# A four-layer graph network on one core: the second layer (graph attention) rebuilt, with its scores from one product and its ELU split over three engines

**Profile.** One profiled execution on the slowest core, in us unless ns is written; L12 is line 12 of the kernel. 1 busy time (PEld: TensorE's weight loads), 2 busy tenths in 40 slices (PEclk: granted clock), 3 DMA queues, 4 the chain that ended last, 5 costly groups with the idle time before them and its releaser, 6 DMA issues.

```text
span 800.8 us, 23866 instructions
## 1 busy us (share of the span) xinstructions
PE 745.7 (93%) x7065; PEld 683.4 (85%) x7065; DVE 683.5 (85%) x2741; ACT 582.2 (73%) x1864; POOL 490.6 (61%) x615
## 2 busy tenths in 40 slices
PE   4999999998988888896999899999999999999995
PEld 3899999998766666676999789999999999999994
DVE  4688888887899999998999888888888888888873
ACT  2544554554788888775676389999999999999985
POOL 1255545555566666666888477666666666766652
PEclk8999999999999999999999999999999999999999
DMA  6333300000000000000000000000000000000001
GB/s 193 93 92 92 92 0 0 0 0 0 2 1 0 0 0 0 0 1 1 1 0 0 1 16 27 14 26 27 27 27 27 27 26 27 27 14 26 27 28 40
DMA packets 21654, 20.01 MB, mean 25 GB/s; under 512 B 2416, under 2 KB 21616, under 8 KB 21616
## 3 DMA queue, kind: packets, MB, share of 16 engines
q1 hardware_dynamic: 19440, 18.16, 7.4%
q10 hardware_dynamic: 2176, 1.44, 0.6%
HBM read 11.21 MB, written 8.39 MB: 24 GB/s over the span
## 4 chain that ended last, share of the span: by engine, by line
PE 72%; DVE 12%; POOL 9%; issue 4%; ACT 1%; POOLq 0%; DVEq 0%; ACTq 0%
PE bank L365 40%; PE bank L1104 7%; POOL xs L801 5%; PE bank L1096 5%; PE bank L1114 4%; PE bank L417 3%; PE bank L143 3%; PE bank L430 3%; DVE stats L107 3%; PE bank L345 3%; POOL rstd L132 3%; DVE tT L840 2%; PE bank L425 1%; DVE prob L845 1%; DVE prob L830 1%
## 5 line engine op out<-in xcount | busy, mean ns | idle before, releaser
L1173 ACT ACTIVATE prob<-wide,small 128x128 f32<-128x128 f32 x512 | 199.0, 394 | 20.0 <-DVE small L1257 19.9
L1222 POOL TENSOR_TENSOR prob<-prob,small 128x512 f32<-128x512 f32 x128 | 133.3, 1042 | 105.0 <-DVE small L1271 105.0
L132 POOL TENSOR_TENSOR rstd<-vare,mhalf 128x2 f32<-128x2 f32 x128 | 89.0, 695 | 99.5 <-DVE vare L121 99.5
L1257 DVE CUSTOM_DVE_ANT_0 wide<-bank,mbias 128x128 f32<-128x128 f32 x512 | 116.1, 282 | 9.4 <-PE bank L1096 9.4
L107 DVE BATCH_NORM_STATS2 stats<-xs 128x6 f32 (+1 forms) x256 | 95.4, 414 | 8.1 <-DMA xs<-in_x_dram 5.2
L1173 ACT ACTIVATION_READ_ACCUMULATOR prob<-wide,small 128x1 f32 x512 | 98.1, 192 | 0.0
L329 ACT ACTIVATE xn<-xs,shift,rstd 128x256 f32 (+1 forms) x128 | 70.3, 601 | 16.7 <-POOL shift L138 16.7
L1180 ACT COPY probT<-bank 128x512 f32<-128x512 f32 x128 | 72.0, 588 | 7.0 <-PE bank L1104 3.8
L1104 PE MATMUL bank<-ident,prob 128*128 128x128 f32 x512 | 73.8, 276 | 1.8 <-POOL prob L1222 1.8
L1104 PEld LDWEIGHTS bank<-ident,prob 128*128 128x128 f32 x512 | 57.2, 141 | 8.9 <-issue 6.0
L355 PE MATMUL bank<-w,hT 128*128 128x257 f32 x256 | 62.5, 387 | 0.8 <-ACT hT L724 0.8
(11 more groups left out here) (132 smaller groups left out, 1959.6 us busy)
## 6 DMA issues: line engine op xcount, KB each, us to landing
out_dram<-xs SPq DMA_DIRECT2D x32, 256.0 KB, 2.1
xs<-in_x_dram SPq DMA_DIRECT2D x28, 256.0 KB, 2.7
xs<-in_x_dram ACTq DMA_DIRECT2D x1, 768.0 KB, 7.8
xs<-in_x_dram ACTq DMA_DIRECT2D x1, 256.0 KB, 4.4
wq<-in_L_gnn_Wq_dram SPq DMA_DIRECT2D x1, 256.0 KB, 4.1
wk<-in_L_gnn_Wk_dram SPq DMA_DIRECT2D x1, 256.0 KB, 4.8
wv<-in_L_gnn_Wv_dram SPq DMA_DIRECT2D x1, 256.0 KB, 7.4
w<-in_L_gnn_W_dram SPq DMA_DIRECT2D x1, 256.0 KB, 8.0
```

The source lines that it names most:

```text
L132: nc.gpsimd.tensor_tensor(rstd[:, b, :], vare[:, b, :], mhalf[:, :], ALU.pow).then_inc(rstd_ready, 1)
L1173: ins = nc.scalar.activation(prob[:, r, i, :], wide[:, r, i, :], ACT.Exp, bias=nmax[r][:, i:i + 1], scale=-1.0, accum_out=rsum[r][:, i:i + 1])
L1222: nc.gpsimd.tensor_tensor(prob[:, r, :, :], prob[:, r, :, :], rinv[r].unsqueeze(2).to_broadcast([128, QUAD, N]), ALU.mult).then_inc(prob_r ...
L1257: nc.vector.tensor_tensor_reduce(out=wide[:, r, i, :], in0=SS[r][:, i * N:(i + 1) * N], in1=mbias[:, :], scale=-1.0, scalar=3e38, op0=ALU. ...
```

**Timings so far.**

| | before |
|---|---|
| median of 3 executions | 803.56 us (803.3 to 804.53) |
| the profiled execution | 802.62 us, span 800.8 us |
| busy over the span: TensorE, VectorE, ScalarE, GpSimd | 745.7 (93%), 683.5 (85%), 582.2 (73%), 490.6 (61%) us |
| second layer's loop | from about 202 to 363 us of the span |
| GpSimd's root of 128x2 (L132), mean of one | 695 ns, 128 times over all layers |
| ELU's upper branch on VectorE (L836), mean of one in the second layer | 679 ns |

**Reference program.**

```python
def _L1_gnn_ref(x, W, a, beta, mask):
    h = jnp.einsum('bnc,cf->bnf', x, W)
    a1, a2 = (a[:F_, 0], a[F_:, 0])
    s1 = jnp.einsum('bnf,f->bn', h, a1)
    s2 = jnp.einsum('bnf,f->bn', h, a2)
    e = jax.nn.leaky_relu(s1[:, :, None] + s2[:, None, :], negative_slope=0.2)
    e = e * mask[None, :, :]
    att = jax.nn.softmax(e, axis=2)
    h_prime = jnp.einsum('bij,bjf->bif', att, h)
    return jax.nn.elu(h_prime + beta * h)
```

**Change tried.** One product now yields `h` and both scores (columns 256 and 257). TensorE spreads s2 by transposing its column, broadcast over 128 columns. VectorE adds s1 and applies the mask in one instruction from PSUM, then the slope, which may follow a mask of zeros and ones. The beta term moves into the attention: `att = exp * rinv + beta * ident`, so that `attT @ h` already is h' + beta h. The ELU becomes `max(u, 0) + min(exp(u), 1) - 1`: ScalarE takes exp(u) from PSUM, GpSimd limits it to [0, 1] and adds it to `xs`, VectorE adds max(u, 0), and the -1 is folded into the third layer's bias row. The layer norm's input is normalised by GpSimd (`centre`) and the ReLU follows in ScalarE's copy; the layer norm's small arguments are made by two `scalar_tensor_tensor` in every layer. The ELU runs three (ScalarE) and four (GpSimd, VectorE) pairs behind the product, `val` has four buffers, the attention's result three banks, and the loops of the layer are written out without a hardware loop. TensorE's first product of the layer waits for the first layer's last update.

```diff
@@
-        w1 = sb("w1", [128, C, D + 1])
-        wa2 = sb("wa2", [128, C, N])
+        w1 = sb("w1", [128, C, D + 2])
+        beta_ident = sb("beta_ident", [128, N])
@@ root_argument (all layers)
-            nc.vector.tensor_scalar(nmean[:, b, :], mv[:, b, :, 0], -1.0, None, ALU.mult)
-            nc.vector.tensor_scalar(vare[:, b, :], mv[:, b, :, 1], EPS, None, ALU.add).then_inc(stats_ready, 1)
+            mean, var = mv[:, b, :, 0], mv[:, b, :, 1]
+            nc.vector.scalar_tensor_tensor(nmean[:, b, :], mean, -2.0, mean, ALU.mult, ALU.add)
+            nc.vector.scalar_tensor_tensor(vare[:, b, :], var, EPS, var, ALU.add, ALU.max).then_inc(stats_ready, 1)
@@
+                    nc.vector.tensor_scalar(beta_ident[:, :], ident[:, :], beta[:, 0:1], None, ALU.mult)
+                    nc.vector.tensor_scalar(rows[:, 0, :], rows[:, 0, :], -1.0, None, ALU.add).then_inc(c_low, 1)
@@ second layer, TensorE
+            def attend(p):
+                nc.tensor.wait_ge(l1_pt_ready, p + 1)
+                nc.tensor.wait_ge(l1_x_done, since(p - 2))
+                for g in range(2):
+                    ins = nc.tensor.matmul(UU[p % 3][:, g * D:(g + 1) * D], attT[:, g, :], valb[p % 4][:, g, 0:D], start=True, stop=True)
+                ins.then_inc(l1_att_done, 1)
...
                 def spread(p):
+                    pe.wait_ge(val_ready, p + 1)
                     pe.wait_ge(e_ready, since(p))
-                    for c in range(C):
-                        ins = nc.tensor.matmul(EE[:, 0:2 * N], wa2[:, c, :], hT[:, c, :, :].rearrange("p g n -> p (g n)"),
-                                               start=(c == 0), stop=(c == C - 1))
+                    for g in range(2):
+                        ins = nc.tensor.transpose(EE[:, g * N:(g + 1) * N],
+                                                  valb[p % 4][:, g, D + 1:D + 2].to_broadcast([128, N]), ident[:, :])
                     ins.then_inc(e_done, 1)
...
+                def step(p):
                     product(p)
+                    if p >= 2:
+                        turn_prob(p - 2)
+                    if p + 1 < PAIRS:
+                        turn(p + 1)
                     else:
                         gather_nodes(pe, HT, 0, xn, l2_xn_ready).then_inc(l2_yt_done, 1)
+                    spread(p)
+                    if p >= 2:
+                        attend(p - 2)
+
+                pe.wait_ge(l0_x_done, PAIRS)
+                for p in range(PAIRS):
+                    step(p)
@@ second layer, ScalarE
+                def copy_h(p):
+                    act.wait_ge(h_done, p + 1)
+                    act.wait_ge(att_done, since(p - 3))
+                    nc.scalar.copy(valb[p % 4][:, :, :], HG[:, :, 0:D + 2]).then_inc(val_ready, 1)
+
+                def copy_pT(p):
+                    act.wait_ge(pt_done, p + 1)
+                    act.wait_ge(att_done, since(p))
+                    nc.scalar.copy(attT[:, :, :], PT[:, 0:2 * N].rearrange("p (g n) -> p g n", g=2)).then_inc(pt_ready, 1)
...
                 def elu_exp(p):
+                    act.wait_ge(att_done, p + 1)
+                    act.wait_ge(added, since(p - 1))
+                    nc.scalar.activation(exp_u[p % 2][:, :, :].rearrange("p g d -> p (g d)"), UU[p % 3][:, :],
+                                         ACT.Exp).then_inc(eu_ready, 1)
+
+                def step(p):
+                    copy_h(p)
+                    if p >= 2:
+                        copy_pT(p - 2)
+                    if p + 1 < PAIRS:
                         copy_hT(p + 1)
...
+                    if p >= 1:
+                        softmax_exp(p - 1)
+                    if p >= 3:
+                        elu_exp(p - 3)
@@ second layer, GpSimd
                 def add(p):
+                    pool.wait_ge(eu_ready, p + 1)
+                    nc.gpsimd.tensor_scalar(exp_u[p % 2][:, :, :], exp_u[p % 2][:, :, :], 1.0, 0.0, ALU.min, ALU.max).then_inc(clip_ready, 1)
+                    pool.wait_ge(clip_ready, p + 1)
+                    nc.gpsimd.tensor_tensor(x_pair(p), x_pair(p), exp_u[p % 2][:, :, :], ALU.add).then_inc(added, 1)
+
+                for p in range(PAIRS + 1):
+                    if p + 2 < PAIRS:
+                        inverse_root(pool, p + 2, stats_ready, rstd_ready, p % 2)
+                        pool.wait_ge(tr_done, p + 1)
+                        centre(pool, p + 2, p % 2, l1_rstd_ready, l1_xn_ready)
                     else:
+                        root_and_shift(pool, p + 2 - PAIRS, l2_stats_ready, l2_rstd_ready, l2_shift_ready, p % 2)
+                    if p >= 4:
+                        add(p - 4)
@@ second layer, VectorE
+                def mask_max(p):
+                    dve.wait_ge(e_done, p + 1)
+                    dve.wait_ge(val_ready, p + 1)
+                    for g in range(2):
+                        ins = nc.vector.scalar_tensor_tensor(masked_e[:, g, :], EE[:, g * N:(g + 1) * N], valb[p % 4][:, g, D:D + 1],
+                                                             adj_sb[:, :], ALU.add, ALU.mult)
+                    ins.then_inc(e_ready, 1)
+                    dve.wait_ge(e_ready, p + 1)
+                    dve.wait_ge(exp_ready, since(p))
+                    nc.vector.scalar_tensor_tensor(leaky_e[:, :, :], masked_e[:, :, :], ALPHA, masked_e[:, :, :], ALU.mult,
+                                                   ALU.max).then_inc(leaky_ready, 1)
+                    dve.wait_ge(leaky_ready, p + 1)
+                    nc.vector.tensor_reduce(nmax, leaky_e[:, :, :], AX_X, ALU.max, negate=True).then_inc(nmax_ready, 1)
+
+                def inverse(p):
+                    dve.wait_ge(exp_ready, p + 1)
                     nc.vector.reciprocal(rinv, rsum).then_inc(rinv_ready, 1)
 
+                def attention(p):
                     dve.wait_ge(rinv_ready, p + 1)
+                    dve.wait_ge(pt_done, since(p))
+                    for g in range(2):
+                        ins = nc.vector.scalar_tensor_tensor(att[:, g, :], exp_e[:, g, :], rinv[:, g:g + 1], beta_ident[:, :],
+                                                             ALU.mult, ALU.add)
+                    ins.then_inc(prob_ready, 1)
+
+                def elu(p):
+                    dve.wait_ge(added, p + 1)
+                    nc.vector.scalar_tensor_tensor(x_pair(p), UU[p % 3][:, :].rearrange("p (g d) -> p g d", g=2), 0.0, x_pair(p),
+                                                   ALU.max, ALU.add).then_inc(x_done, 1)
+
+                def step(p):
...
+                    if p >= 1:
+                        mask_max(p - 1)
+                    dve.wait_ge(freed, when)
+                    moments(dve, ahead, step_sem, (p + 1) % 2)
+                    mean_variance(dve, ahead, step_sem, (p + 1) % 2)
+                    root_argument(dve, ahead, step_sem, ready_sem, (p + 1) % 2)
+                    if p >= 1:
+                        inverse(p - 1)
+                        attention(p - 1)
+                    if p >= 4:
+                        elu(p - 4)
```

More of the change, by code:

```diff
@@ L35, in sem @@
             return ctx.enter_context(nc.semaphore(name))
-        bank = [ctx.enter_context(nc.psum_tensor(f"bank{i}", [128, 512], F32)) for i in range(8)]
+        banks = ctx.enter_context(nc.psum_tensor("bank", [128, 8, 512], F32))
+        bank = [banks[:, i, :] for i in range(8)]
         xs = sb("xs", [128, GRAPHS, D])
@@ L74, in gnn_stack_kernel @@
         tT = sb("tT", [128, C, 2, N])
-        val = sb("val", [128, 2, D + 1])
-        val1 = sb("val1", [128, 2, D + 1])
+        valb = [sb(f"val{b}", [128, 2, D + 2]) for b in range(4)]
+        val = valb[0]
+        leaky_e = sb("leaky_e", [128, 2, N])
+        masked_e = sb("masked_e", [128, 2, N])
+        exp_e = sb("exp_e", [128, 2, N])
+        att = sb("att", [128, 2, N])
+        attT = sb("attT", [128, 2, N])
+        exp_u = [sb(f"exp_u{b}", [128, 2, D]) for b in range(2)]
         relm = sb("relm", [128, 2, N])
@@ L510, in _ @@
                 act.wait_ge(rel_done, PAIRS)
-                nc.scalar.copy(hT_flat, HT[:, :]).then_inc(l1_hT_ready, 1)
-                relu_norm(act, 1, 1, xn, l1_shift_ready).then_inc(l1_xn_ready, 1)
+                nc.scalar.activation(hT_flat, HT[:, :], ACT.Relu).then_inc(l1_hT_ready, 1)
             @block.gpsimd
@@ L546, in _ @@
                     relation_low(p)
-                    root_and_shift(pool, n, l1_stats_ready, l1_rstd_ready, l1_shift_ready, n % 2)
+                    if n > 0:
+                        inverse_root(pool, n - 1, l1_stats_ready, l1_rstd_ready, (n - 1) % 2)
+                        if n == 1:
+                            pool.wait_ge(tr_done, PAIRS)
+                        centre(pool, n - 1, (n - 1) % 2, l1_rstd_ready, l1_xn_ready)
                 inverse_norm(PAIRS - 1)
@@ L639, in gnn_stack_kernel @@
[L639 to L652, removed]
-            nmax, rsum, rinv = small[:, 0:2], small[:, 2:4], small[:, 4:6]
```

(152 more changed lines are left out.)

82 lines of the change are left out of this document (5 added, 77 removed).

**Predicted.** VectorE was taken to bound the second layer: 3.9 us of work plus 0.8 of stalls, 4.7 a pair. Saving 14 us over 31 pairs, less 1 to 2 at the ends, led to about 791; predicted 790 us, range 775 to 804.

**Effect.** Run time went down by 2.6%.

The changed kernel took 783.59 us (median of 4 executions, 783.5 to 784.32), the kernel before 804.04 us beside it. The ratio is 0.9744, with a 95% interval of 0.9726 to 0.9763: about 20.5 us less.

A forecast was written before the change was run, and what follows sets the result against it.

The forecast's parts named there:

- VectorE sets the pace: Second layer: VectorE, busy 151.12 of 155 us, was taken to bound the loop, about 5.15 us a pair before the change.
- The wait inside the limit: Second layer, VectorE's old ELU limit: averages 1319 ns but took 0.43 us with GpSimd idle, so part is waiting.
- VectorE's own work, 3.9 us a pair: Second layer after the change: VectorE's work without stalls, estimated from durations of like shapes at 3.9 us a pair.
- The waits of two-input instructions, 0.8 us a pair: Second layer, VectorE's slope, root's arguments and attention: stalls beside a nearly full GpSimd, 0.8 us a pair.
- GpSimd near 4.2 us with little idle time: Second layer: GpSimd's root, two centring halves, limit and addition grow to near 4.2 us a pair, little idle.
- 1 to 2 us given back at the ends: Second layer's ends: a later first product and a deeper drain give back 1 to 2 us.
- The other side: Second layer: two-input instructions wait out most of a GpSimd instruction, GpSimd waits in turn; 5.4 us a pair, 812 us; slower 0.12.
- the loop's term: Second layer's loop: 31 pairs times 0.45 us, 14 us saved.

**Why the kernel became faster, and why the prediction's sum was off inside its range.**

The prediction was faster, 790 us with a range of 775 to 804; measured were 783.59 us against 804.04, a ratio of 0.9744. The direction and the range held, two terms of the sum did not.

**The main cause.** The second layer's loop went from 157.4 to 128.0 us, 5.15 to 4.24 us a pair, for two reasons: VectorE no longer waits 0.99 us a pair inside one instruction for GpSimd, and TensorE's work fell from 4.5 to 3.8 us a pair. VectorE's own work hardly changed, from 4.16 to 4.04 us a pair; its waits went from 0.99 to 0.20. With the kernel before freed only of that wait (its limit written to PSUM) the loop took 147.5 us and the kernel 791.9, because another wait took its place: the ELU's upper branch then waits for GpSimd's scaling of `h`, in a ring through GpSimd's root that takes 4.77 us a pair. A further copy taken off VectorE left that ring as it was (147.3 us, 791.7). With the whole change but the old product for the second score the ring is gone and TensorE is the limit, 4.61 us a pair: the loop took 141.3 us, of which TensorE was busy 138.1, and the kernel 795.6. So, taken in this order, of the 29.5 us some 10 are the wait of one instruction, 6 the rest of the rebuild (no scaling of `h` on GpSimd, less ScalarE work, longer lags, loops written out; these were not separated), and 13 come once TensorE's second product has gone as well. In another order the shares would differ, and the smaller product in the old kernel alone was not tried.

**VectorE sets the pace: right before, and half right after.** Before, VectorE was busy 151.5 of 157.5 us, with its wait counted in. In the changed kernel 0.34 us a pair of copying put back on VectorE made the loop 12.5 us longer and the kernel 796.3 us, so VectorE has no slack. But GpSimd has none either: VectorE waits 0.20 us a pair for GpSimd's addition, and GpSimd starts its root as soon as VectorE's argument is there. What the step missed as well is how near TensorE stood: its work was read as falling to about 4.1 us a pair, and not as what would hold the pair at 4.6 if it stayed. It fell to 3.8.

**The wait inside the limit: right.** The old limit took 1.42 us beside GpSimd's addition and 0.43 alone; written to PSUM it took 0.69 beside the same addition. One such instruction put into the changed kernel took 1.08 us and cost 16 us in all. The Trainium skill, page "SBUF — State Buffer", section "SBUF: two separate sides", names the mechanism: VectorE's two-port modes, and its instructions with two SBUF inputs against a GpSimd instruction that reads SBUF, share one pair of ports with GpSimd as an exclusive lock. The durations of the limit agree with it.

**VectorE's own work, 3.9 us a pair: close.** A pair takes 4.24 us, of which 0.20 is the wait of the root's argument, so the work is 4.04.

**The waits of two-input instructions, 0.8 us a pair: this step failed, at 0.2 us.** It summed such waits as if a two-input instruction could meet GpSimd's long instructions at any time. The two programs interlock instead. The end of the root's argument releases GpSimd's root, and VectorE itself comes to its attention one reciprocal later, so the attention runs beside the root (0.61 us for its two, the same whether they start 0.03 us into the root, or about 0.4 as in the run with the old product). The slope comes 0.14 us ahead of GpSimd's limit, so the limit waits (0.77 us instead of 0.61) and the slope does not (0.44). With this term the pair was put at 4.7 us, 14 us saved in the loop; measured were 29.5.

**GpSimd near 4.2 us with little idle time: right, with one part mis-sized.** Its root, two centring halves, limit and addition last 0.70, 1.09, 0.77 and 1.27 us, 3.83 us, and with the hand-overs its list fills the 4.24. The limit was put at 1.1 us by the rate of the centring and is 0.61 alone.

**1 to 2 us given back at the ends: this step failed too, at 9.6 us.** The late first product cost 2.1 us, and a run that lets it go ahead of the wait got 2.0 back. The drain cost 7.5: its two slopes take 1.39 us each and the last attention 2.05, because GpSimd's additions, with no centring ahead of them any more, now lie beside them (3.3 us more than in the loop); TensorE, idle for 5.03 us meanwhile, then works at a granted clock of 0.50 (1.2 GHz), 12 matmuls in 2.91 us instead of 1.65 and four in 1.91 instead of about 1.1 (2.0 us). All of these lie on the chain of waits. The remaining 2 us fit the longer lag of four pairs, which was not tested. Moving the last attention product ahead of the third layer's first output product brought 0.3 us only.

**The other side.** The rival was that each two-input instruction waits out most of a GpSimd instruction, for 812 us. Such waits are real, 1.39 us for a slope of 0.44, but occur four times, in three slopes and one attention of the last pairs. In the steady loop there is one of their kind, a root's argument of 0.72 us.

The two mis-sized terms had opposite signs: 15 us of gain too little and about 8 us of loss too little, which left 790 predicted against 783.6. That the number came out within 7 us is in part this cancelling: with the loop's term alone put right (803.6 us less 29.5, and 1.5 given back) the sum would have been about 776, at the edge of the range.

**What to carry to other kernels.**

When one engine paces a loop, read how much of its time is waiting inside its instructions, what would wait next, and how far the next engine is: here VectorE's 5.15 us a pair held 0.99 of waiting, a ring through GpSimd stood behind it at 4.77 and TensorE at 4.6. Freeing that one wait paid 10 us in the loop where the whole change paid 29. Waits inside an instruction appear in no list of waits; compare its duration with the same instruction beside an idle neighbour. Before moving work to GpSimd, list VectorE's instructions that share its port, and see in what order the semaphores put them beside GpSimd's: a fixed order can make the waits vanish in the loop and bring them back at its end. Price a deeper pipeline by its drain, with the waits and the clock that it will have there and not those of the steady loop.

**What the runs showed of the hardware.**

- A VectorE instruction with two SBUF tensor inputs waits for a running GpSimd instruction: the slope took 1.39 us beside an addition against 0.42 to 0.44. So does one with a single input where input and output are both in SBUF: the old limit took 1.42 us against 0.43, and 0.69 beside the same addition with its output in PSUM. One with an input from PSUM and one from SBUF does not: the fused score and mask took 0.60 us for its two halves beside the centring, and 0.59 to 0.61 elsewhere.
- The wait goes both ways: GpSimd's limit took 0.77 us where the slope had started just before it, against 0.61.
- GpSimd's root of 128x2, 0.70 us long, did not hold up the attention's two-input instructions beside it: two of them took 0.61 us when they started 0.03 us into the root and the same 0.4 us into it, in the run with the old product for the second score. By the same section of the Trainium skill's page "SBUF — State Buffer" the pair of ports is held for the whole instruction; here the measurement decides, and the root did not block VectorE for anything like its recorded 0.70 us.
- TensorE had been idle for 5.03 us, with a granted clock of 0.50 in the 5 us that followed. The Trainium skill, page "TensorE: Matmul & The Clock Gate", section "What's actually happening", has two levels, 1.2 and 2.4 GHz; the 0.50 and 1.00 of these windows are those.
- GpSimd's limit (minimum and maximum with constants, 128x512) ran in 0.61 us, while its centring of 128x256 with two per-partition operands took 0.56 for half the columns.
